# Eight cores, two transformer-like layers: the first down-projection waits for the routing difference times tanh instead of the routing weights

### What does this kernel compute?

```
x = layernorm(x + first_attention(x))
h = x + attention(layer_norm(x))                  # 16 heads
t = layer_norm(h)
probs = softmax(t @ w_gate)                       # 8 experts
tw, ti = top_k(probs, 2);  tw = tw / sum(tw)
for e in range(8):                                # every expert is computed for every row
    we  = sum(where(ti == e, tw, 0))
    out = out + we * (gelu(t @ w1[e] + b1[e]) @ w2[e] + b2[e])     # 128 -> 512 -> 128
x = layernorm(x + h + out)
```

### What does the change do?

TensorE's first down-projection waits for a new semaphore, `s_tilt`. VectorE sets it with the product left = (difference of choices) * tanh, two operations ahead of the one that sets `s_weight`. VectorE's own wait after this product is on the new semaphore too. Arithmetic and the order of every engine's operations stay as they were.

```diff
@@ TensorE, down(x)
                 if x == 0:
-                    pe.wait_ge(s_weight, 1)
+                    pe.wait_ge(s_tilt, 1)
                 elif x == 1:
                     pe.wait_ge(s_gmax, 1)
@@ VectorE, routing
             dve.wait_ge(s_gexp, 1)
-            then(nc.vector.tensor_tensor(left[:], left[:], wide(best[:]), ALU.mult))
+            nc.vector.tensor_tensor(left[:], left[:], wide(best[:]), ALU.mult).then_inc(s_tilt, 1)
+            dve.wait_ge(s_tilt, 1)
             then(nc.vector.tensor_tensor(left[:], left[:], hot[:], ALU.add))
             nc.vector.tensor_scalar(weight[:], left[:], 0.5, None, ALU.mult).then_inc(s_weight, 1)
```

More of the change, by code:

```diff
@@ L243, in two_layers @@
             s_hbase s_h""")
-        (s_var3, s_std3, s_hn, s_hT_ps, s_hT, s_gate, s_gmax, s_gexp, s_weight, s_accbase, s_bias, s_up, s_gelu,
+        (s_var3, s_std3, s_hn, s_hT_ps, s_hT, s_gate, s_gmax, s_gexp, s_tilt, s_weight, s_accbase, s_bias, s_up, s_gelu,
          s_down, s_acc, s_var4, s_std4, s_result, s_out) = sems(
-            """s_var3 s_std3 s_hn s_hT_ps s_hT s_gate s_gmax s_gexp s_weight s_accbase s_bias s_up s_gelu
+            """s_var3 s_std3 s_hn s_hT_ps s_hT s_gate s_gmax s_gexp s_tilt s_weight s_accbase s_bias s_up s_gelu
             s_down s_acc s_var4 s_std4 s_result s_out""")
```

### What does the profiler show before the change?

One profiled execution on the slowest core, in us unless ns is written; L12 is line 12 of the kernel. 1 busy time (PEld: TensorE's weight loads), 2 busy tenths in 40 slices (PEclk: granted clock), 3 DMA queues, 4 the chain that ended last, 5 costly groups with the idle time before them and its releaser, 6 DMA issues.

```text
span 147.0 us, 4593 instructions; the slowest of 8 cores (145.8 to 147.0 us)
## 1 busy us (share of the span) xinstructions
PE 123.5 (84%) x1623; PEld 82.5 (56%) x1623; DVE 82.3 (56%) x214; ACT 85.5 (58%) x180; POOL 47.1 (32%) x79
## 2 busy tenths in 40 slices
PE   5986688979756599799998999998977799999970
PEld 5563554639514567365553343433436599999960
DVE  1568878791477853457674668672154643333363
ACT  4066699791453652743688787889327815555440
POOL 7251767577991037395222211210001000000000
PEclk9999999998567558999999999999999999999997
DMA  2770998141000001004159810000000000000001
GB/s 78 162 236 14 222 280 234 20 69 45 4 0 4 7 20 45 0 10 124 49 164 298 290 49 0 4 0 0 4 2 0 0 0 7 0 0 0 0 4 38
DMA packets 8848, 9.13 MB, mean 62 GB/s; under 512 B 4762, under 2 KB 7450, under 8 KB 8314
## 3 DMA queue, kind: packets, MB, share of 16 engines
q1 hardware_dynamic: 8682, 8.77, 21.9%
q10 hardware_dynamic: 144, 0.06, 0.2%
HBM read 7.85 MB, written 0.98 MB: 60 GB/s over the span
## 4 chain that ended last, share of the span: by engine, by line
PE 54%; ACT 16%; DVE 14%; issue 10%; DMA 2%; DVEq 1%; ACTq 0%
PE ps L998 9%; PE ps L981 7%; PE ps L827 6%; PE ps L812 5%; PE ps L785 5%; PE ps L587 3%; DMA early_sb<-early 2%; PE ps L550 2%; PE ps L871 2%; ACT probs L1215 2%; PE ps L733 2%; PE ps L849 2%; PE ps L685 2%; ACT ex L1114 2%; PE ps L700 1%
## 5 line engine op out<-in xcount | busy, mean ns | idle before, releaser
L1520 DVE TENSOR_REDUCE neg_max<-ps 128x2 f32<-128x1024 f32 x16 | 19.2, 1222 | 7.1 <-PE ps L785 7.1
L1215 ACT ACTIVATE probs<-ps 128x512 f32<-128x512 f32 x32 | 18.4, 596 | 3.8 <-PE ps L812 3.0
L1243 ACT ACTIVATE Z<-ps,late_sb 128x256 f32<-128x256 f32 x32 | 13.3, 472 | 12.5 <-PE ps L981 12.3
L998 PE MATMUL ps<-w_sb,Z 128*128 128x128 f32 x128 | 15.5, 275 | 1.1 <-ACT Z L1243 1.1
L998 PEld LDWEIGHTS ps<-w_sb,Z 128*128 128x128 f32 x128 | 15.3, 192 | 1.7 <-issue 1.4
L981 PE MATMUL ps<-M,w_sb 128*128 128x256 f32 x64 | 15.0, 380 | 0.0
L1609 DVE SCALAR_TENSOR_TENSOR sq<-ps,weight,sq 128x128 f32<-128x128 f32 x16 | 5.6, 351 | 15.1 <-PE ps L998 15.1
L550 PE MATMUL ps<-idle 128*128 128x512 bf16 x41 | 13.8, 472 | 0.0
L812 PE MATMUL ps<-Qs,states 128*128 128x256 bf16 x64 | 11.8, 274 | 0.9 <-ACT probs L1215 0.3
L981 PEld LDWEIGHTS ps<-M,w_sb 128*128 128x128 f32 x64 | 11.6, 190 | 1.3
L827 PE MATMUL ps<-probs,Qblk 128*32 128x256 f32 x128 | 10.0, 389 | 0.0
(11 more groups left out here) (222 smaller groups left out, 244.0 us busy)
## 6 DMA issues: line engine op xcount, KB each, us to landing
w_sb<-w SPq DMA_DIRECT2D x4, 1024.0 KB, 11.1
states<-k_scratch SPq DMA_DIRECT2D x2, 288.0 KB
b_sb<-b SPq DMA_DIRECT2D x1, 512.0 KB, 6.0
k_scratch<-U SPq DMA_DIRECT2D x3, 128.0 KB
late_sb<-late SPq DMA_DIRECT2D x1, 347.0 KB, 6.6
Qs<-q_scratch SPq DMA_DIRECT2D x2, 144.0 KB
xT_sb<-xT SPq DMA_DIRECT2D x1, 256.0 KB, 3.3
x<-x_rows SPq DMA_DIRECT2D x1, 256.0 KB, 4.7
```

Source lines behind the costliest of these rows:

```text
L998: mm = nc.tensor.matmul(ps[:, down_banks(x)[q], 0:P], hidden[:, x % 2, f, q * P:(q + 1) * P], w2[:, x, f, :], start=f == 0, stop=f == FF_B ...
L1215: nc.scalar.activation(probs[:, g % 2, k, j:j + 2, :].rearrange("p j t -> p (j t)"), ps[:, TILE_BANKS[k % 2], :], ACT.Exp).then_inc(s_prob ...
L1243: nc.scalar.activation(hidden[:, x % 2, f, :], ps[:, bank, c:c + OWN], ACT.Gelu_apprx_tanh, bias=late[:, n:n + 1]).then_inc(s_gelu, 1)
L1520: nc.vector.tensor_reduce(neg_max[:, p % 2, j * NQ:(j + 1) * NQ], ps[:, 2 * (u % 2):2 * (u % 2) + 2, :], AX, ALU.max, negate=True).then_in ...
```

### What were the times without the change?

| what | value |
|---|---|
| median of 3 runs (lowest, highest) | 148.44 us (148.38, 149.15) |
| profiled execution: its own time, and its span | 148.52 us, 147.0 us |
| spans of the 8 cores | 145.8 to 147.0 us |
| TensorE (PE) busy | 123.5 us, 84% of the span |
| VectorE (DVE) busy | 82.3 us, 56% |
| ScalarE (ACT) busy | 85.5 us, 58% |
| GpSimd (POOL) busy | 47.1 us, 32% |
| down-projection products (line 998), per core | 15.5 us in 128 records |
| up-projection products (line 981), per core | 15.0 us in 64 records |

### What happened to the run time?

Run time stayed within half a per cent, down by 0.27%.

| | before | after |
|---|---|---|
| median of 19 runs each (lowest, highest) | 148.62 us (148.20, 149.15) | 148.19 us (147.75, 148.73) |
| ratio, 95% interval | | 0.9973 (0.9963 to 0.9984) |
| profiled execution: its own time, its span | 148.52, 147.0 us | 147.91, 146.4 us |
| spans of the 8 cores | 145.8 to 147.0 us | 145.1 to 146.4 us |

By the ratio the gain is 0.40 us (0.24 to 0.55 us); the two medians differ by 0.43 us. The forecast was 0.56 us and a time of 147.9 us.

A forecast was written before the change was run, and what follows sets the result against it. TensorE was taken to set the pace from the expert stage's up-projections to the end. Its idle time ahead of down(0) shrinks by 0.56 us, so 148.44 - 0.56 = 147.88 us; predicted 147.9 us, range 147.5 to 148.3 us.

The forecast's parts named there:

- Which wait was last: Ahead of down(0): the routing weights, ending at 117.09 us, released TensorE at 117.34, not the gelu the row names.
- The wake-up of 0.25 us: From the end of the releasing VectorE operation to TensorE's start: 0.25 us, kept for the new semaphore, so down(0) starts at 116.78.
- Nothing behind takes it back: Expert stage after down(0): up(2), down(1) and VectorE's accumulation cause no new wait, so the 0.56 us gain stays whole.
- the tail: Accumulations, last layernorm and store after the expert stage: they hang on TensorE's end at 140.46 us and move with it.
- The sum: Whole kernel: 148.44 - 0.56 = 147.88 us, a gain of 0.4%.
- the one term of the sum: TensorE's idle time ahead of down(0): 117.09 - 116.53 = 0.56 us go, 0.50 us stay.
- a fall of the granted clock: One 3.7 us expert-stage slice at half speed: about 1.8 us more, 149.7 us; slower by over 0.5% had chance 0.08.

### Why was the prediction right, and what it left out?

**The cause of the gain.** The first down-projection was held by the routing weights, which came last of what it waited for. The semaphore it waits for now is set by the product of the logit difference with tanh, two small VectorE operations earlier, 0.28 us each. TensorE's pause ahead of it fell from 1.06 to 0.50 us on all eight cores, and the end of TensorE's work, counted from the start of the expert stage, came 0.56 us earlier (29.07 to 29.08 us against 29.63 to 29.64 us). The whole kernel became 0.40 us faster (ratio 0.9973, 0.9963 to 0.9984).

**Which wait was last.** The prediction held that the weights had released TensorE, though the profile's row of the first down-projection named a gelu. Right: with two more operations ahead of the weights and the gelus where they were, the down-projection came 0.56 us later and the pause grew to 1.62 us. The named gelu was the fourth of expert 1, which the first down-projection does not wait for. In the kernel before, the four gelus of expert 0 and those of expert 1 were:

```profile
113.79 1.70 ACT L1243 ACTIVATE Z<-ps,late_sb 128x256 f32<-128x256 f32 x4
...
115.52 1.70 ACT L1243 ACTIVATE Z<-ps,late_sb 128x256 f32<-128x256 f32 x4
```

Expert 0's, which it needs, ended at 115.49 us, 1.85 us ahead of its start at 117.34. Expert 1's last one ended at about 117.22 us and was merely the last thing to end ahead of that start.

**The wake-up of 0.25 us.** The prediction took the 0.25 us between the weights and TensorE's start over to the new semaphore. Right: from the end of the product with tanh to the first product of the down-projection it was 0.24 us. On the page "Perfetto Trace Analysis" of the Trainium skill, in "Per-instruction lifecycle: what the profiler-reported window actually captures", the time in which a semaphore update propagates lies outside what the profiler shows as busy. This trace agrees, as the 0.24 us stand between the two rows and in neither; how much of them is that propagation, it does not show.

**Nothing behind takes it back.** Right within the stage. VectorE had time to spare: in the changed kernel with the weights made 0.56 us later, the first accumulation began 0.28 us later, the second 0.01 us, and TensorE's end did not move. One reading was off without bearing on the sum: the prediction hung the tail on TensorE's end at 140.46 us, but only the chain of waits leaves TensorE there, and its last down-projection ran to about 142.2 us. Both ends, and VectorE's last operation, came about 0.6 us earlier on that core.

**The sum.** 0.56 us was forecast and 0.40 us measured, with 0.55 us as the upper end of its interval, so the one term of the sum, the 0.56 us between the ends of the two VectorE operations, was right for the stage and stands just outside what the first comparison shows for the whole kernel. No run shows where 0.16 us would have gone. Against a loss speak two results. When both kernels were run again, the changed one's core spans at full clock were on average 0.54 us shorter (145.85 against 146.39 us, each mean known to some 0.1 us), and the kernel before with 0.56 us more pause was 0.62 us slower (0.34 to 0.92 us). Spans of the cores vary by over 1 us within one execution: the expert stage began at 111.44 to 112.61 us on the eight cores of the kernel before. The time is that of the slowest. Whether the 0.16 us are such scatter or a small loss ahead of the stage stays open.

**The clock.** The prediction named a fall of the granted clock as the strongest way to a slower kernel, and set it aside because the change shortens an idle stretch and adds none. The clock did stay full in the comparison (no core of the changed kernel's 19 timed executions had a span above 147.2 us), but the reason given does not hold: less idle time can bring a fall. A core span is the span of one core in one execution. With the pause taken away wholly, 36 of 48 core spans were long, 148.9 us and above, on a chip where none of 96 of the kernel before was above 147.5 us. In the profiled execution the granted clock of all eight cores fell from 1.00 to 0.81 about 6 us into the expert stage and stayed there. That kernel took 151.56 us against 148.47 us, though its stage at full clock was 1.30 us shorter than before. So on that chip the wait, which carries no data that the down-projection needs, kept the clock full. The size was off as well: the prediction priced a fall at 1.8 us, one slice at half speed, and the fall that was seen lasted to the end of the stage at 0.81 and cost 4.5 to 4.6 us of TensorE's time.

What is not shown: that the idle time itself is what holds the clock, rather than the order or timing of what the other engines do in it, and whether 0.50 us of pause would do on the chip where its full removal failed. The changed kernel was not run there, and no kernel with a pause between 0 and 0.50 us was run anywhere. Nor is the pause a guarantee. On another chip long spans came with every kernel: 40 of 88 core spans of the kernel before, 24 of 48 with a pause of 1.62 us, 34 of 104 with one of 0.50 us (the changed kernel, with and without later weights), and 28 of 48 without any. There the shorter pause brought no more falls than the longer ones.

### What carries over to other kernels?

When a row blames a wait on something that the waiting operation does not depend on, list what it does wait for and compare end times. In these traces the releaser ended 0.24 to 0.26 us ahead of the start, and delaying that one alone proved it. In this stage a pause of the engine that sets the pace was worth its full length as long as the clock stayed the same, so price its removal by the granted clock too: here 0.56 us less pause gained 0.4 us, and all of it removed lost 3 us on a chip that had held the full clock before. Take such pauses away in steps, time every step on all cores and on more than one chip, and watch the clock in the dense stretch behind.
